# Softmax weighing turned round: the weights stand, 18 value columns move; order of the work dealt anew

## The edit

The operands of the weighing are exchanged: 64 weights columns of `eT` stand, and 18 columns of values move (two heads of 8 values and a ones column each), so that tokens lie on the partitions and the denominators are columns 8 and 17 of each block. The ones and class-key matmuls go. VectorE adds the class key's part to 16 denominators per couple, takes 16 reciprocals and divides token by token; four matmuls with the identity (`softmax_turn`) turn the result back, and ScalarE copies it to `pvT`. The class key's exponentials are taken once and not eight times over. The orders of work on ScalarE, VectorE and TensorE are dealt anew, those of `up` and `down` too.

```diff
-        vx = sb("vx", 128, NP * 4, 3, 16)
+        vx = sb("vx", 128, NP, 4, 4, D + 1)
 weigh(c, g), TensorE:
-                    pe.wait_ge(s["ec_ready"], c + 1)
...
-                            pe.matmul(bank[PVB[c]][r, J * j:J * j + J],
-                                      vx[:, 4 * (2 * c + j) + 2 * i + g, hh:hh + 2, :].rearrange("p a c -> p (a c)"),
-                                      eT[:, g, 2 * j + hh, J * i:J * i + J], start=(hh == 0), stop=(hh == 1))
-                for j in range(2):
-                    for hh in range(2):
-                        for i in range(2):
-                            r = slice(64 * i + 32 * g, 64 * i + 32 * g + 32)
-                            pe.matmul(bank[PVB[c]][r, J * (2 + j):J * (3 + j)], ones[:, 16 * hh:16 * hh + 32],
-                                      eT[:, g, 2 * j + hh, J * i:J * i + J], start=(hh == 0), stop=False)
-                    for i in range(2):
-                        r = slice(64 * i + 32 * g, 64 * i + 32 * g + 32)
-                        last = pe.matmul(bank[PVB[c]][r, J * (2 + j):J * (3 + j)],
-                                         ec[:, c, g, 4 * j:4 * j + 4, :].rearrange("p h d -> p (h d)"), third[:, i, :], start=False, stop=True)
+                            r = slice(64 * i, 64 * i + 64)
+                            b = 2 * g + hh
+                            last = pe.matmul(bank[PVB[c]][r, 72 * j + 18 * b:72 * j + 18 * b + 18],
+                                             eT[:, g, 2 * j + hh, r],
+                                             vx[:, 2 * c + j, b, 2 * i:2 * i + 2, :].rearrange("p t d -> p (t d)"),
+                                             start=True, stop=True)
+            def softmax_turn(c):
+                pe.wait_ge(s["o_ready"], c + 1)
+                for j in range(2):
+                    for i in range(2):
+                        r = slice(64 * i, 64 * i + 64)
+                        last = pe.matmul(bank[PVB[c]][:, 256 + J * j:256 + J * j + J], o[r, c, J * j:J * j + J],
+                                         ident[r, r], start=True, stop=True)
...
 normalise(c), VectorE:
-                dve.reciprocal(rden[:, c, :], bank[PVB[c]][:, 2 * J:4 * J]).then_inc(s["rden_ready"], 1)
...
-                dve.tensor_tensor(pvT[:, 2 * c:2 * c + 2, :].rearrange("p a j -> p (a j)"),
-                                  bank[PVB[c]][:, 0:2 * J], rden[:, c, :], ALU.mult).then_inc(s["pvT_ready"], 1)
+                pv = bank[PVB[c]][:, 0:144].rearrange("p (n d) -> p n d", d=D + 1)
...
+                dve.scalar_tensor_tensor(den[:, c, :], ec[:, c].rearrange("p j h -> p (j h)"), 1.0 / 3.0, pv[:, :, D],
+                                         ALU.mult, ALU.add).then_inc(s["den_ready"], 1)
...
+                dve.reciprocal(rden[:, c, :], den[:, c, :]).then_inc(s["rden_ready"], 1)
...
+                dve.tensor_tensor(o[:, c, :].rearrange("p (n d) -> p n d", d=D), pv[:, :, 0:D],
+                                  bc(rden[:, c, :], 2, D), ALU.mult).then_inc(s["o_ready"], 1)
 new, ScalarE:
+            def softmax_part_out(c):
+                act.wait_ge(s["pvT_psum"], c + 1)
+                act.activation(pvT[:, 2 * c:2 * c + 2, :],
+                               bank[PVB[c]][:, 256:256 + 2 * J].rearrange("p (a j) -> p a j", a=2), ACT.Copy)\
+                    .then_inc(s["pvT_ready"], 1)
 order of TensorE from the first table on, in words of the calls:
-  table0 turn00 turn01 class_query table1 scores2 turn10 weigh00 turn11 weigh01 table2 weigh10 scores3
-  turn20 table3 turn21 weigh11 weigh20 table_turn0 weigh21 turn30 turn31 table_turn1 table_turn2
-  centre z0, weigh30 weigh31, centre z1, variance z0, table_turn3, centre z2 ...
+  table0 turn00 class_query table1 turn01 scores2 table2 turn10 weigh00 weigh01 turn11 table3 scores3
+  weigh10 softmax_turn0 turn20 table_turn0 weigh11 turn21 weigh20 table_turn1 turn30 table_turn2
+  softmax_turn1 turn31 weigh21
+  centre z0, weigh30 weigh31 softmax_turn2, centre z1, variance z0, softmax_turn3 table_turn3, centre z2 ...
 order of the feed-forward layer:
-  up1 up2 up3 down0 down1 up4 up5 down2 down3 up6 up7 down4 down5 down6 down7
+  up1 up2 down0 up3 up4 down1 up5 down2 down3 up6 up7 down4 down5 down6 down7
```

More of the change, by code:

```diff
@@ L58 @@
 EPS = 1e-5
-CONST = [("cent", 128), ("same_head", 128), ("headmask", HG), ("half", 2), ("ones_w", 48), ("third", 2 * J)]
+CONST = [("cent", 128), ("same_head", 128), ("headmask", HG), ("half", 2)]
 TOKW = [("wp1", 64), ("wp2", 64), ("b1", 1), ("bp1", 1), ("bp2", 1), ("cls", 1), ("g2", 1), ("b2", 1),
@@ L87, in build @@
 def build(nc, patches_tm, w1_pack, identity, const, tokw, attw, ffnw, toeplitz, table_cls,
-          nothing, br, out):
+          vx_start, br, out):
     with ExitStack() as ctx:
@@ L178, in build @@
         eT = sb("eT", 128, 2, 4, 128)
-        ec = sb("ec", 128, NC, 2, 8, D)
-        rden = sb("rden", 128, NC, 2 * J)
+        ec = sb("ec", 128, NC, 2, 8)
+        den = sb("den", 128, NC, 16)
+        rden = sb("rden", 128, NC, 16)
+        o = sb("o", 128, NC, 2 * J)
         pvT = sb("pvT", 128, NP, J)
@@ L231, in build @@
             ein_ready eT_psum e_ready tb_psum pv_psum eT_ready ec_ready
-            pvT_ready v_psum vx_ready vx2_ready vt_psum vT_ready cq_psum cq_mx cq_in_ready cq_e_ready
+            pvT_ready o_ready pvT_psum den_ready v_psum vx_ready vx2_ready vt_psum vT_ready cq_psum cq_mx cq_in_ready cq_e_ready
             cq_s_ready cq_v_ready cq_den_ready cq_n_ready cq_r_ready cq_o_ready s_psum mx0_ready
@@ L253, in _ @@
             sp.dma_start(cst[:, :], const).then_inc(s["in_const"], 16)
-            sp.dma_start(vx[:, :, :, :].rearrange("p a b c -> p (a b c)"), nothing).then_inc(s["in_vx"], 16)
+            sp.dma_start(vx[:, :, :, :, :].rearrange("p a b t c -> p (a b t c)"), vx_start).then_inc(s["in_vx"], 16)
             sp.dma_start(ffw[:, :], ffnw).then_inc(s["in_ffnw"], 16)
@@ L448, in values_out @@
                 act.wait_ge(s["in_vx"], 16)
-                act.activation(vx[0:64, 16 * a:16 * a + 16, 0::2, 0:D],
-                               bank[VB[a]][0:64, 0:256].rearrange("p (a b d) -> p a b d", b=2, d=D), ACT.Copy)\
+                act.activation(vx[0:64, 4 * a:4 * a + 4, :, 0::2, 0:D].rearrange("p a b t d -> p (a b) t d"),
+                               bank[VB[a]][0:64, 0:256].rearrange("p (a t d) -> p a t d", t=2, d=D), ACT.Copy)\
                     .then_inc(s["vx_ready"], 1)
@@ L476, in class_key_exp @@
                 act.wait_ge(s["mx_ready"], c + 1)
-                act.activation(ec[:, c].rearrange("p g h d -> p (g h) d"),
-                               bc(mx[:, c].rearrange("p g h -> p (g h)"), 2, D), ACT.Exp, scale=-1.0).then_inc(s["ec_ready"], 1)
+                act.activation(ec[:, c].rearrange("p j (g h) -> p j g h", g=2),
+                               mx[:, c].rearrange("p g (j h) -> p j g h", j=2), ACT.Exp, scale=-1.0)\
+                    .then_inc(s["ec_ready"], 1)
+            def softmax_part_out(c):
[3 more added lines that the diff above has]
+                    .then_inc(s["pvT_ready"], 1)
             def residual_rows_out():
@@ L502, in _ @@
             residual_rows_out()
+            class_key_exp(0)
             keys(1)
-            class_key_exp(0)
             values_out(1)
+            queries()
             exps(0, 0)
-            queries()
             exps(0, 1)
@@ L511, in _ @@
             table_out(0)
+            class_key_exp(1)
             weights_out(0, 0)
-            class_key_exp(1)
+            exps(1, 0)
+            table_out(1)
             weights_out(0, 1)
-            exps(1, 0)
+            class_query_exp()
             exps(1, 1)
-            table_out(1)
-            class_query_exp()
+            table_out(2)
+            class_key_exp(2)
             weights_out(1, 0)
-            class_key_exp(2)
+            exps(2, 0)
+            exps(2, 1)
             weights_out(1, 1)
-            exps(2, 0)
-            table_out(2)
-            exps(2, 1)
+            table_out(3)
+            softmax_part_out(0)
             weights_out(2, 0)
-            table_out(3)
             class_key_exp(3)
+            exps(3, 0)
             weights_out(2, 1)
-            exps(3, 0)
             exps(3, 1)
             weights_out(3, 0)
+            softmax_part_out(1)
             weights_out(3, 1)
@@ L545, in _ @@
             squares("z", 0)
+            softmax_part_out(2)
             squares("z", 1)
+            softmax_part_out(3)
             inverse_stds("z", 0)
@@ L551, in _ @@
             inverse_stds("z", 2)
+            squares("h", 0)
             inverse_stds("z", 3)
-            squares("h", 0)
             squares("h", 1)
@@ L817, in normalise @@
             def normalise(c):
+                pv = bank[PVB[c]][:, 0:144].rearrange("p (n d) -> p n d", d=D + 1)
                 dve.wait_ge(s["pv_psum"], c + 1)
-                dve.reciprocal(rden[:, c, :], bank[PVB[c]][:, 2 * J:4 * J]).then_inc(s["rden_ready"], 1)
```

(97 more changed lines are left out.)

## What the kernel has to compute

```python
attn = softmax(einsum('bhqd,bhkd->bhqk', q, k) * scale, axis=-1)   # 8 heads of 8
attn = attn + rel_bias[None]
out = einsum('bhqk,bhkd->bhqd', attn, v)
out = (out - mean) * rsqrt(var + eps) * ln_gamma + ln_beta
```

## The kernel as it stood

| | |
|---|---|
| time, median of 2 runs | 94.57 us (92.25 and 96.88) |
| the profiled execution's own time | 92.39 us |
| its span in the profile | 90.6 us |
| TensorE busy | 81.3 us (90%), 798 matmul records |
| VectorE busy | 60.9 us (67%) |
| ScalarE busy | 55.2 us (61%) |
| chain of waits by engine | PE 75%, ACT 13%, DVE 4% |
| granted TensorE clock, mean | 0.996 |

### Profiler output for the unedited kernel

How to read it: one execution, slowest core, us unless ns; L and a number is a source line. 1 busy time by engine, 2 the same in 40 slices (tenths; PEclk the granted TensorE clock), 3 DMA queues, 4 the chain that set the end, 5 groups by cost and what they waited for, 6 DMA issues and landing times.

```text
span 90.6 us, 2105 instructions
## 1 busy us (share of the span) xinstructions
PE 81.3 (90%) x798; PEld 53.2 (59%) x798; DVE 60.9 (67%) x184; ACT 55.2 (61%) x118; POOL 18.2 (20%) x31
## 2 busy tenths in 40 slices
PE   4999999997899999999996999999699889999800
PEld 1576567895676657689795889653443234345600
DVE  0398468086647949899598737689733699994860
ACT  0518348787764897905706542499799997986000
POOL 7000000000045354480401400000046600000620
PEclk9999999999999999999999999999999999999998
DMA  1938992000000000000000000000000000000035
GB/s 39 283 109 268 317 381 78 7 4 0 0 0 0 11 0 0 0 0 7 0 0 7 0 0 7 0 0 0 0 0 0 0 0 11 0 0 0 0 147 203
DMA packets 2569, 4.25 MB, mean 47 GB/s; under 512 B 544, under 2 KB 2048, under 8 KB 2560
## 3 DMA queue, kind: packets, MB, share of 16 engines
q1 hardware_dynamic: 1984, 3.60, 12.0%
q10 hardware_dynamic: 576, 0.53, 1.7%
HBM read 3.34 MB, written 0.79 MB: 46 GB/s over the span
## 4 chain that ended last, share of the span: by engine, by line
PE 75%; ACT 13%; DVE 4%; issue 2%; DVEq 1%; POOL 1%; ACTq 0%; POOLq 0%
PE bank L1379 6%; PE bank L1361 5%; PE bank L1226 5%; PE bank L1205 5%; PE bank L1190 5%; PE bank L1253 4%; PE bank L1318 4%; PE bank L1328 4%; PE bank L1233 4%; PE bank L951 4%; PE bank L943 3%; ACT rstd L334 3%; PE bank L1418 3%; ACT rstd L337 3%; PE bank L1028 2%
## 5 line engine op out<-in xcount | busy, mean ns | idle before, releaser
L472 ACT ACTIVATE eT<-bank 128x512 f32<-128x512 f32 x8 | 4.7, 594 | 8.5 <-PE bank L1237 6.9
L574 ACT ACTIVATE gl<-bank,ffw 128x386 f32<-128x386 f32 x16 | 8.0, 582 | 0.7 <-PE bank L1361 0.7
L307 POOL TENSOR_TENSOR tb<-tb,cterm 128x512 f32<-128x512 f32 (+1 forms) x4 | 5.1, 1275 | 11.6 <-ACT tb L464 11.6
L314 POOL TENSOR_TENSOR xh<-x,h 128x386 f32<-128x386 f32 x4 | 4.0, 1004 | 17.0 <-DVE x L891 16.9
L1328 PE MATMUL bank<-zq,same 128*128 128x386 f32 x16 | 6.7, 500 | 0.7 <-ACT zq L537 0.7
L1361 PE MATMUL bank<-x,ffw 64*128 64x386 f32 x32 | 6.8, 521 | 0.5 <-ACT gl L574 0.5
L807 DVE TENSOR_REDUCE mx<-bank 128x8 f32<-128x512 f32 x8 | 5.2, 687 | 3.0 <-PE bank L1190 3.0
L282 POOL TENSOR_SCALAR xTm<-xT,xclsT 128x256 f32<-128x256 f32 x2 | 1.9, 926 | 22.9 <-DVE xT L716 22.9
L1226 PE MATMUL bank<-eT,vx 128*32 128x64 f32 x128 | 5.1, 222 | 0.8 <-ACT eT L472 0.8
L1233 PE MATMUL bank<-eT,cst 128*32 128x64 f32 x128 | 5.9, 218 | 0.0
L1379 PE MATMUL bank<-gl,ffw 128*64 128x386 f32 x32 | 5.8, 497 | 0.0
(11 more groups left out here) (187 smaller groups left out, 194.6 us busy)
## 6 DMA issues: line engine op xcount, KB each, us to landing
out<-zq SPq DMA_DIRECT2D x4, 193.0 KB, 2.2
vx<-nothing SPq DMA_DIRECT2D x1, 768.0 KB, 6.5
toep<-toeplitz SPq DMA_DIRECT2D x1, 642.0 KB, 4.0
ptm<-patches_tm ACTq DMA_DIRECT2D x2, 192.0 KB, 3.5
ptm<-patches_tm SPq DMA_DIRECT2D x2, 192.0 KB, 3.8
atw<-attw SPq DMA_DIRECT2D x1, 352.0 KB, 2.8
ffw<-ffnw SPq DMA_DIRECT2D x1, 321.0 KB, 6.9
cst<-const SPq DMA_DIRECT2D x1, 219.0 KB, 5.1
```

The costliest lines, as they stand in the source:

```text
L307: pool.tensor_tensor(tb[0:rows_t, t, 8 * g:8 * g + 8, :], tb[0:rows_t, t, 8 * g:8 * g + 8, :], bc(cterm[0:rows_t, t].rearrange("p h d -> p ...
L574: act.activation(gl[:, 2 * (m % SLOTS) + t, :], bank[UB[m % 2][t]][:, 0:GC], ACT.Gelu_apprx_tanh, bias=b1[:, m % 2:m % 2 + 1]).then_inc(s[ ...
```

## A guess before measuring

TensorE was taken to bound the attention until ScalarE binds. Routing 3.3 us earlier and at most 0.4 us from the tail were summed to about 3.5 us off 92.4 us: 88.9 us, range 86.8 to 91.8.

## Measured

Run time went down by 4.5%.

| | before | after |
|---|---|---|
| median time | 92.39 us (10 runs) | 88.15 us (11 runs) |
| profiled execution's own time, span | 92.39, 90.6 us | 87.98, 86.2 us |
| TensorE busy, records | 81.3 us, 798 | 77.8 us, 638 |
| VectorE / ScalarE busy | 60.9 / 55.2 us | 57.5 / 55.8 us |
| chain of waits: PE, ACT, DVE | 75%, 13%, 4% | 77%, 8%, 6% |

The ratio is 0.955, with a 95% interval of 0.9516 to 0.9583: about 4.2 us less. Some runs of a kernel take 1.5% or more above its fastest (up to 97.39 us before and 90.27 after), whatever the edit, and the ratios leave them out. (One slip in the diff above: the turn back writes the rows `r` of its half of the bank, and not all 128.)

The account below looks back on a forecast made before the run.

Parts of the forecast that it names:

- TensorE bounds the attention, one for one.: Attention, 28 to 62 us: matmul time removed before the first centring moves the rest forward until ScalarE binds.
- Eight new weighings of 0.55 us and four turns back of 0.30, net 3.5 us ahead of the first centring.: TensorE in the attention: weighings save 5.4 us, turns back add 1.2, net 4.2, some 3.5 of it before the first centring.
- The orders.: Orders of work on the engines: no gain counted in the attention, only 0.4 us at most from up and down.
- ScalarE binds the normalisations, and half of its 2.52 us of idle time closes.: Both normalisations: ScalarE binds, about half its 2.52 us idle behind the last weighings closes, new copies take some back.
- VectorE's shorter reciprocal: VectorE, per couple: loses a 954 ns reciprocal, keeps the 292 ns multiplication, gains two small operations of about 0.2 us.
- the longer path of a couple: Each couple's path in the attention grows by a turn and a copy, about 1 us, open only for the last couple.
- The routing starts 3.3 us earlier.: Start of the routing, behind attention and normalisations: expected 3.3 us earlier.
- The tail hardly moves, 0.4 us at most from the new order of up and down.: Behind the routing: token choice ends at 82.7 us, last down at 83.2, so reordering up and down gives at most 0.4.
- The feared other side: Attention: reloads cost 1 us per weighing and TensorE waits at each turn back, 93.5 us; slower by over 2% given 0.05.

## Looking back

### Why the prediction was right, and where it missed

The time forecast was 88.9 us and the measured one 88.15 (ratio to before 0.955). **The main cause is TensorE's time in the weighing:** on the chain of waits one weighing took 1.24 us before, 0.57 of it for the values and 0.66 for the denominators, and takes 0.52 to 0.65 after, as 16 matmul records do the work of 40. Put into the old orders of work, the new weighing alone gave 1.9 us (ratio 0.979), with about 1.3 us lost to a fall of the TensorE clock in its profiled execution; its one run at a mean clock of 0.996 took 89.73 us, 2.8 less than the kernel before. With the new orders in both kernels the new weighing is worth 3.1 us (91.1 to 91.5 against 88.15).

- *TensorE bounds the attention, one for one.* Right. With every weighing of the changed kernel issued twice, six extra ones of 0.47 us lengthened the stretch from the first scores to the first centring by 2.80 us.
- *Eight new weighings of 0.55 us and four turns back of 0.30, net 3.5 us ahead of the first centring.* The size held, a part of the reason did not. The estimate went under the value projection's row, 0.62 us, "since fewer columns move". But in the weighing the values alone took 0.57 us with 32 columns standing and 64 moving, and 0.58 with 64 standing and 18 moving: 36 ns per record in both. That 0.55 came out near is in part luck. By these rows the exchange made nothing faster by itself; it let the denominators ride along as two more moving columns, so that 40 records became 16. With only the 16 records on the ones matrix left out of the old kernel, the stretch from the first scores to the first centring fell by 2.68 us, just their rows; the other eight, with the class key, have 0.22 us a weighing by theirs. The Trainium skill ("TensorE: Matmul & The Clock Gate", "Back-to-back issue gap") has a floor of about 25 ns per matmul for any moving width up to 64 columns. The ones records with 64 moving took 28 ns each and a repeated new weighing with 18 took 29, which lies near it per record; one float32 matmul is two records here, so a whole matmul took 56 to 58. The term that was mis-sized is the turn back, the matmuls with the identity that turn a couple's divided result: 0.38 us, not 0.30, or 47 ns per record in its group of 8. The weighing's net on that stretch is 3.3 us by the rows of the two chains, and 3.0 in the old orders with the clock's loss taken off.
- *The orders.* This step failed by leaving out: the sum gave the dealt-anew orders nothing in the attention. With the old weighing they gave 1.2 us alone (ratio 0.987), 1.04 of it ahead of the first centring by its trace. One group of transposes moved behind a weighing fills a wait for ScalarE's copy, and TensorE idles 0.26 us there and not 0.85; with that group alone moved back, the stretch to the first centring grew by 0.45 us. With the new weighing the orders are worth more, 2.2 us (a ratio of 0.979 without them and 0.955 with them), as in the old orders the clock fell.
- *ScalarE binds the normalisations, and half of its 2.52 us of idle time closes.* Wrong. Half would be 1.3 us, less what the copies take back, and the sum then had less at the routing (3.3 us) than ahead of the first centring (3.5), which does not follow from its own terms. From the first centring, with which the normalisations start, to ScalarE's load of the Gelu table behind them 16.33 us became 15.98, 0.35 less. In the new order, with the first square of the second normalisation ahead of an inverse deviation, ScalarE left the chain, which runs through TensorE's matmuls until 64.6 us. But its idle time hardly closed: the turns back and copies opened waits around the second square (1.08 us before one copy, 0.56 before the square, 0.54 before the next copy), 2.18 us together for the 2.52. With the new weighing in the old orders the chain went through ScalarE again, and the stretch took 16.72 us.
- *VectorE's shorter reciprocal was given no price of its own, and the longer path of a couple was to lie open only for the last.* A reciprocal of 128x128 put back as extra work in each couple of the changed kernel, 3.8 us in all, cost 0.8 us, nearly all of it in TensorE's wait for couple 2's turn back, the last but one.
- *The routing starts 3.3 us earlier.* The Gelu table load came 4.4 us earlier: 3.9 from the attention (by the rows of the traces 3.3 from the weighing and 0.6 from the orders), 0.35 from the normalisations and 0.2 from ahead of the scores.
- *The tail hardly moves, 0.4 us at most from the new order of up and down.* Its rows, 82.7 and 83.2 us, would allow 0.5. It gave nothing: 20.3 to 20.4 us from the table load to the end in every kernel, with either order.

The feared other side, TensorE waiting at each turn back for VectorE and ScalarE, shows only as 0.28 us ahead of couple 2's. The two shares of the cause can't be added cleanly: the weighing gave 1.9 us alone, the orders 1.2 alone, and both together 4.2. The 1.1 us between is about what the fall of the clock took from the first (1.3 in its profiled execution).

### What to carry to other kernels

Count records before columns: with 32 or 64 columns standing a matmul record of the weighing cost 28 to 36 ns here, whether 18 or 64 columns moved, so a sum that rides along as an extra column of a needed matmul is almost free, while a matmul of its own isn't. Where one engine bounds a stretch, its busy time there converts into time one for one, but fill its waits with independent work of its own list as well: a reorder by one place gave 0.5 us. When the profile has a shorter path, look again at who binds the next stage rather than closing its gaps on paper.

### What the runs showed of the hardware

- The granted clock fell to half (1.2 GHz) for about 3 us in the kernel with the new weighing and the old orders, some 2 us after an idle time of 0.85 us on TensorE. The kernel before, and the changed one with a single group moved back, have an idle time of 0.85 us too and kept a clock of 1.0 around it; so did the changed kernel with the long reciprocal put back, with an idle time of 1.09 us. So that idle time alone doesn't bring the fall, and its cause stays open. It cost 1.3 us on that stretch: a turn back took 0.62 us for 0.38, four transposes 1.04 for 0.59.
- The same weighing cost 0.58 us alone, 0.52 on average in a pair and 0.47 as a repeat: some 0.1 us shows at the start of a group when the kind of work changes on TensorE. Four transposes took 0.59 us behind a weighing and 0.44 behind the table's matmuls. That it is the group's first weight load which shows is argued from this, not shown.
- A reciprocal of 128x128 took 0.95 us on VectorE, one of 128x16 0.25 or 0.20, the multiplication of the same 128x128 0.29: the reciprocal's price grows with its elements, though not in proportion (four times for eight times as many).
